# Splitting the block transfers of a score-tile pair between SyncE's and ScalarE's DMA queues

### What does this kernel compute?

```python
def ref(x, Wq, bq, Wk, bk, Wv, bv, rel_h, rel_w):
    xf = x.reshape(b, c, n)
    q = jnp.einsum('oc,bcn->bon', Wq, xf) + bq[None, :, None]
    k = jnp.einsum('oc,bcn->bon', Wk, xf) + bk[None, :, None]
    v = jnp.einsum('oc,bcn->bon', Wv, xf) + bv[None, :, None]
    content_content = jnp.einsum('bci,bcj->bij', q, k)
    rel = (rel_h + rel_w).reshape(c, n)
    content_position = jnp.einsum('cp,bcj->bpj', rel, q)
    attention = jax.nn.softmax(content_content + content_position, axis=-1)
    return jnp.einsum('bcj,bij->bci', v, attention).reshape(b, c, w, h)

x = x + ref(group_norm(x), ...)      # GroupNorm with 16 groups
```

### Which lines change?

For every pair of score tiles, SyncE issues the transfers of the first two partition groups as before; those of the other two are issued by ScalarE, at the next even step, between the copy to `pt_hi` and the exponential. ScalarE waits there for the same semaphore, `turned`. The last pair of an image is issued in step 0 of the next. Pairs 0 to 2 of the first image keep their four transfers on SyncE.

```diff
@@ SyncE: move_pair
                 sp.wait_ge(turned, b * T + 2 * m + 2)
-                for i in range(QUADS):
+
+                for i in range(QUADS if isinstance(b, int) and b == 0 and m < PAIRS - 1 else QUADS // 2):
                     sp.dma_start(pt_raw[:, h, i, slot], blocks[i * Q32:(i + 1) * Q32, slot]).then_inc(moved[m], 16)
@@ ScalarE
+            def move_rest(b, m):
+                h, slot = m // 2, m % 2
+                act.wait_ge(turned, b * T + 2 * m + 2)
+                for i in range(QUADS // 2, QUADS):
+                    act.dma_start(pt_raw[:, h, i, slot], blocks[i * Q32:(i + 1) * Q32, slot]).then_inc(moved[m], 16)
+
@@ ScalarE: batch
                     turned_high(b, s)
+                    if s % 2 == 0 and s > 0:
+                        move_rest(b, s // 2 - 1)
+                    elif s == 0:
+                        move_rest(b - 1, PAIRS - 1)
                     exponent(b, s, False)
                     normalise(b, s)
@@ ScalarE: after the last batch
             batch(B - 1, 1, "last")
+            move_rest(B - 1, PAIRS - 1)
             for m in range(2):
                 for a in range(2):
                     tail_high(m, a)
```

### What did one profiled run look like?

One profiled execution on the slowest core, in us unless ns is written; L12 is line 12 of the kernel. 1 busy time (PEld: TensorE's weight loads), 2 busy tenths in 40 slices (PEclk: granted clock), 3 DMA queues, 4 the chain that ended last, 5 costly groups with the idle time before them and its releaser, 6 DMA issues.

```text
span 1785.6 us, 25283 instructions
## 1 busy us (share of the span) xinstructions
PE 1773.8 (99%) x8594; PEld 1497.5 (84%) x8594; DVE 1450.4 (81%) x1656; ACT 1130.0 (63%) x1442; POOL 565.1 (32%) x327
## 2 busy tenths in 40 slices
PE   8999999999999999999999999999999999999999
PEld 6788888888888888888888888888888888888888
DVE  8888888888888888878888888888888887888766
ACT  4666666666666666666666666666666666666654
POOL 5323333223332233331333322333223333133310
PEclk9999999999999999999999999999999999999999
DMA  3555545555445555455554555544555545455445
GB/s 118 143 137 131 146 117 135 131 143 149 114 121 147 145 131 131 114 155 129 131 148 116 135 132 143 148 116 119 148 144 130 132 114 153 129 131 125 122 106 130
DMA packets 121078, 236.07 MB, mean 132 GB/s; under 512 B 14048, under 2 KB 14816, under 8 KB 121056
## 3 DMA queue, kind: packets, MB, share of 16 engines
q1 hardware_dynamic: 119968, 235.19, 51.9%
q10 hardware_dynamic: 1088, 0.59, 0.1%
HBM read 67.96 MB, written 33.55 MB: 57 GB/s over the span
## 4 chain that ended last, share of the span: by engine, by line
PE 97%; DVE 2%; ACT 0%; issue 0%; DMA 0%; DVEq 0%
PE scores L449 38%; PE sums L471 13%; PE sums L473 13%; PE sums L472 13%; PE stage L426 3%; PE stage L425 3%; PE stage L424 3%; PE stage L408 3%; PE stage L410 3%; PE stage L409 3%; DVE local L741 0%; DVE neg_max L856 0%; ACT probs L623 0%; DVE blocks L851 0%; PE scores L509 0%
## 5 line engine op out<-in xcount | busy, mean ns | idle before, releaser
L856 DVE TENSOR_REDUCE neg_max<-scores 128x1 f32<-128x1024 f32 x256 | 312.7, 1222 | 176.3 <-PE scores L449 176.1
L623 ACT ACTIVATE probs<-scores,neg_max 128x1024 f32<-128x1024 f32 x256 | 286.1, 1118 | 191.0 <-DVE neg_max L856 189.3
L851 DVE STREAM_TRANSPOSE blocks<-probs 128x1024 f32<-128x1024 f32 x256 | 317.5, 1240 | 98.5 <-ACT probs L629 91.6
L1048 POOL TENSOR_TENSOR u_lo<-u_sum,u_hi 128x512 fp32r<-128x512 f32 x126 | 164.1, 1302 | 723.9 <-ACT u_hi L590 723.9
L471 PE MATMUL sums<-pt_hi,v_hi 128*128 128x512 f32 x1008 | 392.4, 389 | 0.1
L472 PE MATMUL sums<-pt_lo,v_hi 128*128 128x512 f32 x1008 | 392.2, 389 | 0.0
L473 PE MATMUL sums<-pt_hi,v_lo 128*128 128x512 f32 x1008 | 392.1, 389 | 0.0
L841 DVE TENSOR_TENSOR pt_lo<-pt_raw,pt_hi 128x1024 fp32r<-128x1024 f32 x252 | 341.3, 1355 | 18.3 <-ACT pt_hi L616 18.0
L629 ACT ACTIVATE probs<-probs,row_inv 128x1024 f32<-128x1024 f32 x256 | 295.1, 1153 | 87.4 <-DVE row_inv L861 87.4
L449 PE MATMUL scores<-z_hi,u_hi 128*128 128x512 f32 x1024 | 320.3, 394 | 1.1 <-ACT u_hi L590 1.1
L449 PE MATMUL scores<-z_lo,u_hi 128*128 128x512 f32 x1024 | 316.4, 390 | 0.0
(11 more groups left out here) (94 smaller groups left out, 2248.7 us busy)
## 6 DMA issues: line engine op xcount, KB each, us to landing
pt_raw<-blocks SPq DMA_DIRECT2D x512, 256.0 KB, 4.7
resid<-in_x SPq DMA_DIRECT2D x64, 512.0 KB, 5.2
out<-resid SPq DMA_DIRECT2D x63, 512.0 KB, 5.2
front<-in_x SPq DMA_DIRECT2D x30, 1024.0 KB, 4.9
front<-in_x SPq DMA_DIRECT2D x4, 512.0 KB, 3.8
out<-resid SPq DMA_DIRECT2D x4, 128.0 KB, 2.0
wq_sb<-in_L_conv_Wq ACTq DMA_DIRECT2D x1, 256.0 KB, 3.1
wk_sb<-in_L_conv_Wk ACTq DMA_DIRECT2D x1, 256.0 KB, 3.7
```

The source lines that it names most:

```text
L623: act.activation(probs[:, s % 2, :].rearrange("p (q t r) -> p q t r", q=QUADS, r=Q32), scores[s % 2][:].rearrange("p (t r q) -> p q t r", ...
L851: dve.transpose(blocks[:, slot, :, :, at], probs[:, s % 2, :].rearrange("p (q t r) -> p q t r", q=QUADS, r=Q32)).then_inc(turned, 1)
L856: dve.tensor_reduce(neg_max[:, s % 2:s % 2 + 1], scores[s % 2][:], AX.X, ALU.max, negate=True).then_inc(max_done, 1)
L1048: pool.tensor_tensor(u_lo[:, m, at], u_sum[:, c % 2, :], u_hi[:, m, at].bitcast(F32), ALU.subtract).then_inc(u_ready, 1)
```

### What were the times without the change?

| | before |
|---|---|
| time, median of 3 | 1787.41 us (1787.25 to 1789.55) |
| profiled execution | 1787.4 us, span 1785.6 us |
| granted TensorE clock | 1.000 |
| PE busy | 1773.8 us (99%) |
| DVE busy | 1450.4 us (81%) |
| ACT busy | 1130.0 us (63%) |
| POOL busy | 565.1 us (32%) |
| share of the chain that ended last | PE 97%, DVE 2% |
| DMA queue of SyncE | 235.19 MB, 51.9% of 16 engines |

### Did it help?

New time over old: 1.0044, so close to no change.

| | before | after |
|---|---|---|
| time, median | 1787.39 us (1787.21 to 1789.55, 7 runs) | 1795.88 us (1792.65 to 1798.20, 7 runs) |
| profiled execution, span | 1787.4, 1785.6 us | 1795.88, 1794.1 us |
| ratio after to before | | 1.0044, 95% interval 1.0034 to 1.0053 |
| granted clock of the profiled execution | 1.000 | 0.998 (executions at 1.000 took 1792.65 to 1798.20) |

What follows compares the result with a forecast made beforehand. The prediction took TensorE to bound the kernel, with the chain of waits 97% PE. Slips absorbed by idle time and no gain at the end summed to 0 us, giving 1787.5 us, between 1785.3 and 1797.

Steps and rivals of the forecast that it cites:

- the likeliest case: Whole kernel: time unchanged within 0.2%, predicted at 1787.5 us, chance 0.75.
- its sum: Whole kernel: the expected delays are absorbed and the last pair's earlier landing gains nothing, 0 us in all.
- its slow case: ScalarE's issues held back, 3.0 us per pair; PE waits perhaps 1.5 us per batch, 46.5 us in all; slower, chance 0.22.
- The two issues: ScalarE's queue, ahead of the exponential of every even step: two issues expected to take about 1.15 us per pair.
- The exponential was to slip: ScalarE, even steps: exponential 0.8 us later in step 2, 1.0 in step 6; step 4 absorbs the issues, step 0 likewise.
- The slip was to be gone one step later: VectorE, after each late exponential: its idle time, 5.5 us per batch, about 1 us per step, takes up the slip.
- The nearest deadline of TensorE: PE's next accumulation: the finished sums it needs were taken as the nearest deadline, about 2 us off.
- The way to the other side: ScalarE's issues held back: four stalls of 1 to 2.6 us per batch exceed VectorE's free 5.5; about 1834 us, slower 0.22.

### Why was the prediction half right?

The main cause first (a batch is one image in 8 steps, a step one tile of the scores). ScalarE's second issue of a pair takes 1.3 to 1.9 us (median 1.74) and stands between the copy `pt_hi` and the exponential. With one issue in place of two the kernel took 1787.44 us against 1787.50 of before on the same chip, with two 1795.88: the second transfer of a pair on ScalarE's queue is the cause of the 8.5 us. As far as the traces show, it acts mainly through VectorE. The exponential comes late. VectorE's centring in step 2, the subtraction that prepares the image two ahead, slips behind the start of GpSimd's scaling and takes 2.9 us in place of 1.23. ScalarE's copy `z_hi` and GpSimd's `z_lo`, the high and low parts of the next image, come late, and TensorE waits for `z_lo` in step 5. With the centring moved ahead of the reciprocal, and both issues left where they are, the kernel took 1789.15 us: 6.7 of the 8.5 us were back.

- TensorE bounds the kernel, and nothing can be gained because it hardly idles. Right: no kernel here was faster than before by more than its interval. The last pair's earlier transfers gave nothing at the end.
- The time, 1787.5 us with a range of 1785.3 to 1797. The range held 1795.88; the likeliest case, no change within 0.2%, did not come, and slower by over 0.2% (given 0.22) did. No step of the prediction leads to a loss of this size: its sum gave 0 us and its slow case 46.5. That the range held is luck as far as the mechanism goes.
- The two issues were to take about 1.15 us on ScalarE, taken from SyncE's first two (0.55 and 0.60 us). This term was mis-sized: ScalarE's two took 0.58 and 1.65 us in the mean. SyncE's third and fourth took 3.0 us together, and the prediction read that as the third place in one queue; it showed on the second place of another queue, while SyncE's own second took 0.60. What holds an issue stays open, and neither simple count fits. By the place in its own queue ScalarE's second should have taken 0.60. By the order over both queues, the third issue of a pair took 1.20 us before and 0.60 after (medians), and the fourth 1.62 before, 1.74 after, and 1.27 with three on SyncE and one on ScalarE.
- The Trainium skill says in DMA: Bandwidth & Descriptors, Issuing engines are not separate DMA queues, that transfers of all issuing engines run on the same 16 DMA engines, and that issuing from several only saves the sequencer's time. The traces agree in that the second queue did not take the held time away: the four issues took 3.98 us of SyncE before (means), and 1.15 us of SyncE with 2.23 us of ScalarE after; no row here shows the 16 engines one by one. In Perfetto Trace Analysis, DMA Optimizations, it says that balancing over the issuing engines may help where generating descriptors is the bottleneck; SyncE was not one here, as it stood waiting for VectorE's `blocks` for 1006.1 of the 1785.6 us.
- The exponential was to slip by 0.8 us in step 2 and by 1.0 in step 6, while step 4 absorbs the issues and step 0 is like it. In steps 2 and 6 the first issue runs beside the copy `pt_hi` and costs nothing; the second holds the exponential in all four even steps, by 0.88, 1.13, 0.84 and 0.55 us in steps 0, 2, 4 and 6. Step 4 did not absorb them because its two issues took 2.3 us, not 1.15; in the batch read they ended 0.63 us behind the row maximum. For steps 2 and 6 together the forecast was 1.8 us and 1.68 was measured, but by two errors that offset each other, the free first issue and the dear second.
- The slip was to be gone one step later, because VectorE idles 5.5 us per batch. This step failed. The durations of before were carried over unchanged, but the centring lay 0.4 us ahead of GpSimd's scaling (1018.11 against 1018.51), and a slip of more than that puts it behind. That adds 46.7 us to the centring (39.2 to 85.9 in the whole run), 1.5 us per batch. The lateness then lasts: the row maximum starts 1.86 us behind its scores in the step after the centring, and still 0.53 us three steps later, where before it was 0.04. VectorE's wait for scores fell from 176.3 to 18.6 us. With the centring moved ahead of the reciprocal it was 109.2 us, and the row maximum was back at 0.04 us. An estimate from the two traces: VectorE's transposition behind the centring came 3.03 us later after its scores than before, 1.47 of them from the longer centring; without these the row maximum would have been some 0.4 us late in place of 1.86.
- The Trainium skill says in SBUF — State Buffer, SBUF: two separate sides, that a VectorE operation with two SBUF inputs and a GpSimd operation that reads SBUF hold one port pair in turn, whoever starts first, for the whole instruction. The traces agree. One scaling takes 2.15 us undisturbed. In the kernel after, the first ended at 1027.06, 1.74 us behind the centring's start; 1.74 + 1.23 = 2.97, and 2.83 was measured. The other way round, in the kernel before, the centring came first, and it was GpSimd's first scaling that took 2.87 us (median). In the kernel with the scaling put off, `pt_lo` took 2.94 us in place of 1.22.
- The nearest deadline of TensorE was to be about 2 us off, at the finished sums. It was nearer, and another one: in the kernel before `z_lo` ends at 1037.47 and its first reader's weight load (second half) starts at 1039.18 us, 1.7 us, with further loads directly behind. With only the copy `z_hi` of step 4 brought forward by one operation of 0.6 us, 3.0 of the 8.5 us came back (1792.87 us).
- The way to the other side was seen, with the right start, ScalarE's issues held back, but at 1834 us. All four even steps were held, as it said, but by 0.55 to 1.13 us in place of 1 to 2.6, since the two issues took 2.23 us, not 3.0, and in two of the steps the first ran beside the copy. A kernel that puts 2.08 us of copies into every even step, with no transfer moved, took 1820.71 us.

What stays open is how the loss divides between the collision of the centring with the scaling and the mere lateness of the centring; the estimate of 0.4 against 1.86 us speaks for the collision, but no run shows it. With no transfer moved, a centring that was put late and took 1.88 us in the mean cost 5.3 us; and a kernel in which GpSimd's scaling was put off to clear the centring took 1801.33 us, since the scaling then met `pt_lo`. No run had the hold and no collision at all with the centring in its old place. Nor did any run part the second issue's hold from the later landing of its transfer; against the landing speaks that the kernel with the centring moved kept it and lost only 1.6 us.

### What carries over to other kernels?

A DMA issue on a compute engine's queue is priced by the place at which it stands, the work it can run beside, and what the other queues have just issued: here the first was free and the second cost 8.5 us, so move one and look before moving two. A slip that is small against the idle time of an engine can still change the durations of what follows: look for operations of VectorE and GpSimd that only just miss each other, and ask on which side of each other they fall afterwards. Where the bounding engine has no waits, list its deadlines with their margins, all of them, before calling a delay absorbed. Idle time before an operation is no room for an issue by itself: compare when the issue ends with when the awaited input is ready, and do not rely on the releaser that a view names.

### What did the runs show of the hardware?

- Issues of the same 256 KB transfer took 0.54 to 0.66 us when first or second of SyncE's (but for one of 1.42), and up to 1.91 us when the second on ScalarE's queue while SyncE's two were under way; from issue to landing ScalarE's took 6.7 us (median) with two, and 5.0 us with one.
- ScalarE's queue can issue a transfer while its previous operation is still running: in step 2 the first issue began at 1021.31, inside the copy `u_hi` (1021.20 to 1021.83), and the second began at 1021.89, inside the copy `pt_hi` (from 1021.74). The next operation waits for the issue: the exponential started 0.17 us behind the end of the second issue in step 2 and in step 4.
- One VectorE subtraction of 128x1024 f32 with both inputs in SBUF took 1.22 us alone and up to 2.95 us when it started behind a GpSimd scaling of 2.15 us. Each delays the other by its order: the first of the two scalings took 2.87 us (median) with the subtraction 0.4 us ahead of it, and the second took 3.15 us when the subtraction, already waiting, went between the two; with the subtraction out of the way both took 2.15.
